# Graph attention, two layers: low one-hots on ScalarE, two columns and a vector in PSUM, and a message product in two halves

**Profiler page.** One profiled execution on the slowest core, in us unless ns is written; L12 is line 12 of the kernel. 1 busy time (PEld: TensorE's weight loads), 2 busy tenths in 40 slices (PEclk: granted clock), 3 DMA queues, 4 the chain that ended last, 5 costly groups with the idle time before them and its releaser, 6 DMA issues.

```text
span 3798.1 us, 54517 instructions
## 1 busy us (share of the span) xinstructions
PE 2276.7 (60%) x11461; PEld 1688.1 (44%) x11462; DVE 2214.1 (58%) x6391; ACT 1162.3 (31%) x2751; POOL 2036.7 (54%) x1970
## 2 busy tenths in 40 slices
PE   4556666666666666699344444444444447777776
PEld 2344444454444544587233323323333235666665
DVE  5456565665565656533365555555555575666666
ACT  0145554554555544344222222222222201111111
POOL 0255555555556555500477777766677725444443
PEclk9777888888888788799666666666667668888888
DMA  4666666666666666111577777777777765555655
GB/s 140 205 182 174 178 184 183 187 184 184 186 183 184 183 182 181 51 63 65 163 224 215 218 214 217 215 211 216 209 221 221 216 192 192 197 187 193 198 191 170
DMA packets 365788, 698.85 MB, mean 184 GB/s; under 512 B 77381, under 2 KB 247103, under 8 KB 365738
## 3 DMA queue, kind: packets, MB, share of 16 engines
q0 software_dynamic: 134784, 425.63, 38.0%
q1 hardware_dynamic: 220010, 255.75, 21.4%
q10 hardware_dynamic: 10944, 16.89, 1.2%
HBM read 597.23 MB, written 100.85 MB: 184 GB/s over the span
## 4 chain that ended last, share of the span: by engine, by line
PE 31%; another core or an unknown queue 28%; DVE 22%; issue 13%; DMA 2%; DVEq 2%; SPq 1%; ACT 1%; POOL 0%; ACTq 0%; POOLq 0%
PE ps_px L944 10%; DVE sb_score L1558 4%; PE ps_pa L957 3%; DVE sb_prod L1752 3%; PE ps_px L957 3%; PE ps_pn L1086 3%; PE ps_px L1037 2%; DVE sb_wide L1745 2%; PE ps_px L1048 2%; PE ps_pa L1127 2%; DVE sb_prod L1552 2%; DVE sb_wide L1567 1%; PE ps_px L920 1%; DMA sb_msg<-lo_rows 1%
## 5 line engine op out<-in xcount | busy, mean ns | idle before, releaser
L944 PE MATMUL ps_px<-sb_parts 128*128 x2430 | 460.1, 351 | 615.1 <-DVE sb_wide L1745 461.5
L944 PEld LDWEIGHTS ps_px<-sb_parts 128*128 128x128 bf16 x2430 | 278.1, 122 | 763.9 <-DVE sb_wide L1745 484.5
L823 POOL DMA_INDIRECT sb_ring<-proj_rows,sb_idx x324 | 362.6, 1119 | 459.9 <-issue 340.2
L823 POOL DMA_INDIRECT sb_ring<-kv_rows,sb_idx x324 | 320.9, 991 | 345.1 <-issue 214.6
L957 PE MATMUL ps_pa<-sb_wide,sb_onehot 128*128 128x264 f32 x864 | 299.4, 479 | 265.4 <-DVE sb_wide L1567 199.3
L823 POOL DMA_INDIRECT sb_parts<-kv_rows,sb_idx x324 | 314.9, 972 | 199.4 <-DVE sb_wide L1567 101.1
L944 PE MATMUL ps_px<-sb_parts,sb_xwm 128*128 x2430 | 400.2, 310 | 23.5 <-DMA sb_parts<-part_rows 16.3
L823 POOL DMA_INDIRECT sb_w<-narrow_rows,sb_idx x324 | 349.6, 1079 | 99.0 <-issue 98.7
L957 PE MATMUL ps_px<-sb_wide,sb_onehot 128*128 128x264 f32 x756 | 266.9, 487 | 223.5 <-DVE sb_wide L1567 173.1
L1745 DVE TENSOR_TENSOR sb_wide<-ps_px,sb_ring 128x516 f32<-128x516 f32 x162 | 109.9, 690 | 430.0 <-remote 424.2
L944 PEld LDWEIGHTS ps_px<-sb_parts,sb_xwm 128*128 128x128 bf16 x2430 | 271.0, 112 | 157.0 <-issue 58.4
(11 more groups left out here) (281 smaller groups left out, 4504.4 us busy)
## 6 DMA issues: line engine op xcount, KB each, us to landing
sb_bits<-dst_short SPq DMA_DIRECT2D x280, 192.0 KB
x_edges<-sb_ring SPq DMA_DIRECT2D x54, 768.0 KB
sb_slots<-x_edges SPq DMA_DIRECT2D x54, 768.0 KB
x_edges<-sb_slots SPq DMA_DIRECT2D x27, 768.0 KB
sb_w<-x_edges SPq DMA_DIRECT2D x27, 768.0 KB
sb_msg<-lo_rows SPq DMA_DIRECT2D x28, 576.0 KB
kv_rows<-sb_slots ACTq DMA_DIRECT2D x25, 256.0 KB, 2.8
sb_parts<-part_rows SPq DMA_DIRECT2D x28, 193.5 KB
```

Of the source, the lines that this page charges most:

```text
L823: pool.indirect_dma_start(out=out[:, i, :], out_offset=None, in_=rows, in_offset=bass.IndirectOffsetOnAxis(ap=idx[:, 2 * p + i:2 * p + i + ...
L944: mm = pe.matmul(into, hots_t[L][:, 2 * p + i, :], flat(visit_parts[:, bass.ds(parity, 1), a, 0:width]), start=(a == 0), stop=(a == 2))
```

**Timings so far.**

| what | value |
|---|---|
| median of 3 runs | 3816.65 us (3797.08 to 3823.5) |
| profiled execution: time, span | 3799.88 us, 3798.1 us |
| busy: PE, VectorE, ScalarE, GpSimd | 60%, 58%, 31%, 54% |
| 150 to 1500 us (pass one): VectorE, ScalarE, GpSimd busy | 792.05, 675.07, 793.10 us of 1350 |
| 1900 to 2950 us (pass two): VectorE, ScalarE, GpSimd busy | 603.26, 229.47, 736.79 us of 1050 |
| DMA in the two stretches: share of time, GB/s | 0.63, 184; 0.73, 217 |

**Computes.**

```python
# layer 0: attention over edges, 8 heads of 32, then an MLP
q, k, v = feat @ Wq.T + bq, feat @ Wk.T + bk, feat @ Wv.T + bv      # each (n, H, HD)
score = clip(einsum('ehd,ehd->eh', q[edge_dst], k[edge_src]) / sqrt(HD), -10, 10)
ex = exp(score - segment_max(score, edge_dst)[edge_dst])
alpha = ex / segment_sum(ex, edge_dst)[edge_dst]
wv = segment_sum(alpha[:, :, None] * v[edge_src], edge_dst).reshape(n, C)
x = feat + wv @ Wp.T + bp
h = gelu(layernorm(x, ln_g, ln_b) @ W1.T + b1) @ W2.T + b2
x0 = layernorm(feat + x + h)
# layer 1: additive attention, normalised over the SOURCE of each edge
z = leaky_relu((x0 @ W_s.T)[src] + (x0 @ W_t.T)[dst], 0.2)
e = z @ W_attn.T
alpha = exp(e - m[src]) / segment_sum(exp(e - m[src]), src)[src]
out = layernorm(x0 + segment_sum(x0[src] * alpha, dst) @ W_fc.T + b_fc)
```

**Patch.** In pass two the low one-hots, one VectorE comparison over 128 x 3840 elements, are made by ScalarE as Relu(1 - |iota - low|), tile by tile for the absolute value and six tiles at a time for the Relu. The two extra columns of a row go straight from PSUM and the gathered row into `low_dots`, without a copy through `zbuf`; the attention vector is read from PSUM; the product of high one-hots and exponentials is three instructions. In pass one the clip is a scalar_tensor_tensor with a tile of floors, and the message product of a pair is two instructions, one on either side of the score sums of a later pair.

```diff
             def denominators(v, g):
                 if g == 0:
                     pe.wait_ge(dv, v + 1)
+                pe.wait_ge(lo_hots, v * HALVES + g + 1 + HALVES)
                 for j in range(g * R, (g + 1) * R):
-                    mm = pe.matmul(pn[:, 0:3 * W], lo_hot[:, :, j], hi_ex[:, :, :, j].rearrange("p a n -> p (a n)"),
+                    mm = pe.matmul(pn[:, 0:3 * W], lo_hot[:, j, :], hi_ex[:, :, :, j].rearrange("p a n -> p (a n)"),
...
+            def low_onehots(t0, v, h):
+
+                act.wait_ge(lo_hots, v * HALVES + h + 1)
+                act.sem_inc(act_seen, 1)
+                for j in range(h * R, (h + 1) * R):
+                    ins = act.activation(lo_away[:, j, :], iota_b[:], ACT.Abs, bias=src_lon[:, bass.ds(t0 + j, 1)])
+                ins.then_inc(lo_far, 1)
+                act.wait_ge(lo_far, v * HALVES + h + 1)
+                act.sem_inc(act_seen, 1)
+                act.wait_ge(dpe, v * HALVES + h + 1)
+                act.activation(lo_hot[:, half(h), :], lo_away[:, half(h), :], ACT.Relu, bias=1.0, scale=-1.0).then_inc(lo_hots, 1)
...
+            def node_half(v, earlier=None):
+                if earlier is not None:
+                    fetch_low(earlier)
+                    t0, = value_low()
                 for h in range(HALVES):
+                    if earlier is not None:
+                        low_onehots(t0, earlier, h)
                     node_distances(1, v, h)
...
+            node_half(1)
+            score_exps(0)
+            with act.Fori(0, total - 2) as u:
+                node_half(act.snap(u + 2), u)
+                score_exps(act.snap(u + 1))
...
             def clipped(v, p):
                 dve.wait_ge(red1, v * PAIRS + p + 1)
-                dve.tensor_scalar(score[:, p % FLIGHT], score[:, p % FLIGHT], CLIP, -CLIP, ALU.min, ALU.max).then_inc(clp1, 1)
-
-            def messages(v, p):
+                dve.scalar_tensor_tensor(out=score[:, p % FLIGHT], in0=score[:, p % FLIGHT], scalar=CLIP,
+                                         in1=floor[:].rearrange("p (j h) -> p j h", j=2), op0=ALU.min, op1=ALU.max).then_inc(clp1, 1)
+
+            def messages(v, p, i):
 
                 dve.wait_ge(exp1, v * PAIRS + p + 1)
-                dve.tensor_tensor(sums_in[:, pair(p), 0:C].rearrange("p j (h d) -> p j h d", h=H),
-                                  kv_pairs[p][:, :, C:2 * C].rearrange("p j (h d) -> p j h d", h=H),
-                                  sums_in[:, pair(p), C:C + H].unsqueeze(3).broadcast_to([P, 2, H, HD]),
-                                  ALU.mult).then_inc(slots_free[0], 1)
+                at = 2 * (p % FLIGHT) + i
+                ins = dve.tensor_tensor(sums_in[:, at, 0:C].rearrange("p (h d) -> p h d", h=H),
+                                        kv_pairs[p][:, i, C:2 * C].rearrange("p (h d) -> p h d", h=H),
+                                        sums_in[:, at, C:C + H].unsqueeze(2).broadcast_to([P, H, HD]), ALU.mult)
+                if i:
+                    ins.then_inc(slots_free[0], 1)
...
+                    messages(v, p, 0)
                     if p + 4 < PAIRS or not last:
                         scores(*later(v, p + 4))
-                    messages(v, p)
+                    messages(v, p, 1)
...
-                if step == "low":
-                    t0 = visit_value(dve, "tile", v)
-                    dve.wait_ge(dpe, v * HALVES + HALVES)
-                    dve.tensor_tensor(lo_hot, low_iota, src_lob[:, bass.ds(t0, G)].unsqueeze(1).broadcast_to([P, P, G]), ALU.is_equal)
-                if step == "spread":
-                    done("part2")
+                if step in ("spread0", "spread1", "spread2"):
+                    a = int(step[-1])
+                    done(f"part{a}")
                     dve.wait_ge(dh, v + 1)
-                    dve.tensor_tensor(hi_ex, hi_hot.unsqueeze(1).broadcast_to([P, 3, W, G]),
-                                      ex_parts.unsqueeze(2).broadcast_to([P, 3, W, G]), ALU.mult).then_inc(dv, 1)
-
-            WEIGHED = {1: ["low"], 3: ["ex"], 4: ["part0"], 5: ["left1"], 6: ["part1", "high"], 7: ["left2", "part2", "spread"]}
+                    ins = dve.tensor_tensor(hi_ex[:, a], hi_hot, ex_parts[:, a].unsqueeze(1).broadcast_to([P, W, G]), ALU.mult)
+                    if a == 2:
+                        ins.then_inc(dv, 1)
+
+            WEIGHED = {2: ["high"], 3: ["ex"], 4: ["part0"], 5: ["spread0", "left1"], 6: ["part1"], 7: ["spread1", "left2"], 8: ["part2"], 9: ["spread2"]}
...
-                    dve.tensor_tensor(zbuf[:, pair(p), :], px[:, places(p), 0:CW], proj_slots(p)[:, :, 0:CW], ALU.add).then_inc(slots_free[1], 1)
+                    dve.tensor_tensor(zbuf[:, pair(p), 0:C], px[:, places(p), 0:C], proj_slots(p)[:, :, 0:C], ALU.add)
+                    dve.tensor_tensor(low_dots[:, :, 2 * p:2 * p + 2].rearrange("p c j -> p j c"), px[:, places(p), C:CW],
+                                      proj_slots(p)[:, :, C:CW], ALU.add).then_inc(slots_free[1], 1)
...
-                    dve.tensor_copy(low_dots[:, :, 2 * p:2 * p + 2].rearrange("p c j -> p j c"), zbuf[:, pair(p), C:CW])
                     for i in (0, 1):
-                        ins = dve.scalar_tensor_tensor(out=prod[:, p % 3, i * C:i * C + C], in0=zbuf[:, 2 * (p % FLIGHT) + i, 0:C], scalar=0.0, in1=attn_hi[:],
+                        ins = dve.scalar_tensor_tensor(out=prod[:, p % 3, i * C:i * C + C], in0=zbuf[:, 2 * (p % FLIGHT) + i, 0:C], scalar=0.0, in1=attn_high,
```

More of the change, by code:

```diff
@@ L123, in build @@
         eps = sb("eps", [P, 1])
+        floor = sb("floor", [P, 2 * H])
         ndst_f = sb("ndst_f", [P, TPAD])
@@ L128, in build @@
         src_hib = sb("src_hib", [P, TPAD], BF16)
-        src_lob = sb("src_lob", [P, TPAD], BF16)
+        src_lon = sb("src_lon", [P, TPAD])
         e_all = sb("e_all", [P, TPAD])
@@ L197, in build @@
         xt = tr
-        stats0 = sb("stats0", [P, NB, 6])
-        mv0 = sb("mv0", [P, NB, 2])
-        rstd0 = sb("rstd0", [P, 2, NB])
+        stats0 = prod[:, 2, 0:6 * NB].rearrange("p (s n) -> p s n", s=NB)
+        mv0 = prod[:, 2, 6 * NB:8 * NB].rearrange("p (s n) -> p s n", s=NB)
+        rstd0 = prod[:, 2, 8 * NB:10 * NB].rearrange("p (a s) -> p a s", a=2)
         normed = hn[:, 0]
@@ L259, in build @@
         pn = psum("pn", [P, 512])
+        attn_bank = pa[:, C:2 * C]
         def streamed(p):
@@ L282, in build @@
         moved_set = sem("moved_set")
-        acc_clear = sem("acc_clear")
         xt_in = [sem(f"xt_in{s}") for s in range(NB)]
@@ L292, in build @@
         gathered_x = {p: sem(f"gathered_x{p}") for p in range(PAIRS) if not streamed(p)}
-        idx_in = [[sem(f"idx_in{L}_{c}") for c in range(THIRDS)] for L in range(3)]
+        idx_in = [[sem(f"idx_in{L}_{c}") for c in range(THIRDS if L < 2 else 2)] for L in range(3)]
         pool_seen = sem("pool_seen")
@@ L332, in build @@
         dv = sem("dv")
+        lo_far = sem("lo_far")
+        lo_hots = sem("lo_hots")
         dh = sem("dh")
@@ L516, in build @@
         den_at = kv_at + G * P // 2 + 16
-        lo_hot = spare_b[:, 2 * den_at:2 * den_at + G * P].rearrange("p (n j) -> p n j", j=G)
-        low_iota = spare_b[:, 0:G * P].rearrange("p (n j) -> p n j", j=G)
+        lo_hot = spare_b[:, 2 * den_at:2 * den_at + G * P].rearrange("p (j n) -> p j n", j=G)
+        lo_away = spare_b[:, 0:G * P].rearrange("p (j n) -> p j n", j=G)
         hi_at = 2 * den_at + G * P
@@ L1351, in _ @@
                     act.copy(target[:, s, 0:C], px[:, s, C:2 * C]).then_inc(na, 1)
-            def node_half(v):
+            def low_onehots(t0, v, h):
[8 more added lines that the diff above has]
+                act.activation(lo_hot[:, half(h), :], lo_away[:, half(h), :], ACT.Relu, bias=1.0, scale=-1.0).then_inc(lo_hots, 1)
+            fetch_low, value_low = visit_registers(act, "act_low", "tile")
+            def node_half(v, earlier=None):
+                if earlier is not None:
+                    fetch_low(earlier)
+                    t0, = value_low()
                 for h in range(HALVES):
+                    if earlier is not None:
+                        low_onehots(t0, earlier, h)
                     node_distances(1, v, h)
@@ L1359, in node_half, with low_half @@
                 node_onehots(1, v, HALVES - 1)
+            def low_half(v):
+                fetch_low(v)
+                t0, = value_low()
+                for h in range(HALVES):
+                    low_onehots(t0, v, h)
             def score_exps(v):
@@ L1364, in score_exps @@
                 act.activation(ex_v, dots[:, 2], ACT.Exp, bias=shift[:, 0:1]).then_inc(den_ex, 1)
+            act.sem_inc(lo_hots, HALVES)
             node_half(0)
-            with act.Fori(0, total - 1) as u:
-                node_half(act.snap(u + 1))
-                score_exps(u)
+            node_half(1)
[3 more added lines that the diff above has]
+                score_exps(act.snap(u + 1))
+            low_half(visit_before(act))
```

(33 more changed lines are left out.)

**Forecast.** It took pass two's 45 us visits as set by GpSimd's thirty gathers and one hand-over. Pass two 50 us less and pass one some 20 less gave 3816 - 70 = 3745 us, range 3690 to 3805.

**Effect.** Slower: a run takes 1.6% more time than it did.

The changed kernel took 3865.53 us (median of 10 runs, 3848.06 to 3872.52), the kernel before 3802.18 us (10 runs, 3787.63 to 3823.5): a ratio of 1.0158, with a 95% interval of 1.0132 to 1.0185. It is slower by 1.6%, where it was forecast to be faster by 1.9%.

The account below looks back on a forecast made before the run.

Parts of the forecast that it names:

- 50 us off pass two: Pass two: GpSimd's gathers, slowed by VectorE instructions, speed up once low one-hots and column copies leave VectorE; 50 us less.
- some 20 off pass one: Pass one: the new clip removes most of the gathers' 24 us excess, the split message costs 7 us; some 20 us less.
- VectorE has time to spare, and what it spends counts only where it slows GpSimd: Pass two: VectorE had itself waited 15.34 us at the hand-over, so its work matters only through slowing GpSimd's gathers.
- only three stalls of a visit feel it: 7 us: Pass one: the split message costs VectorE 0.09 us a pair, of which a visit's three stalls feel 7 us.
- With the clip no longer a tensor-scalar, most of the gathers' excess in pass one goes: 24 us: Pass one: gathers' excess of 0.03 us x 810 = 24 us should mostly go with the changed 181 ns clip.
- Gathers slowed by the low one-hots get faster, 50 us: Pass two: gathers averaging 1.119 us in the ring speed up without VectorE's low one-hots and column copies; 50 us less.
- both sources that the prediction named: Pass two gather excess: a third from the low one-hots; of the rest, 20 us given to copies of two columns.
- the third that it kept for the product with the high one-hots: Pass two: a third of the gathers' excess, put down to the product with high one-hots, which stays, cut in three.
- The rival that was named: Pass two: low one-hots on ScalarE delay PE's denominators, 3 us in 27 visits, gathers still slowed; 3890 us; slower overall 0.10.

**Why the prediction was wrong.**

The change made the kernel 1.58% slower (3802 to 3866 us, 63 us). The prediction said 3745 us, 70 us less than the 3816 us it started from: 50 us off pass two and some 20 off pass one. By the traces pass one became 32 us longer and pass two 45. One cause is shown: splitting the message product of pass one cost 25 us. Of the rest, some 35 us in pass two, the parts are only bounded. Undone on the chip, one after the other:

1. **The message product of pass one in two instructions: 25 us.** With the product in one instruction again and all else as changed, the kernel took 3839 us (ratio 1.0092 instead of 1.0158), and pass one ended at 1571.7 us as before the change, not at 1603.1. The two intervals do not touch.
2. **The product of high one-hots and exponentials ending at pair 9 instead of pair 7.** Back at pair 7 it gave 11 us by the ratios (1.0129, its interval overlapping that of the change) and 16 us by single traces, so its share in this change is likely and not shown. With the low one-hots on VectorE, late product and early high one-hots (pair 2 instead of 6) together cost 87 us of pass two: 1432 us with them, 1345 us with the steps of the weights where they had been.
3. With the split, the late product and the columns all undone, and the low one-hots still on ScalarE, 0.55% or 21 us remains (3821 us; the interval, 0.25 to 0.85%, leaves out nought); the product's place and the columns together are then 14 us, with intervals that overlap. With the split undone, all weights' steps and the low one-hots where they had been, 0.38% remains (3817 us). No single cause of this rest was isolated.

**"VectorE has time to spare, and what it spends counts only where it slows GpSimd": this step failed, and with it the sum.** The prediction saw VectorE idle for 15 us of a visit and took its own work as nearly free. It had the split's price by the pitches, 0.09 us a pair, and then let only three stalls of a visit feel it: 7 us. Measured from start to start, the whole product holds VectorE 0.60 us and a half 0.33 us, so the price is 0.06 us a pair, 24 us for 405 pairs, and undoing the split gave back 25 us. All or nearly all of it is felt, where the prediction let 7 us be felt. (With the halves side by side pass one ended 18 us late, so in that one trace 6 to 13 us hang on the place of the first half.) What fits this is that VectorE stands, then works pairs off back to back while GpSimd waits for the slots that they free, so that each pair's delay lies in that burst: GpSimd's waits for the message product over the whole of pass one went from 315 to 344 us. The Trainium skill, page "VectorE: DVE Perf Modes", section "The TRN2 errata — SBUF-src ops pay a fixed extra latency per instruction", gives a fixed cost of 58 cycles at 0.96 GHz for a VectorE instruction that reads SBUF, an estimate of 60 ns, and advises tiles of at least 512 elements; the trace agrees with its 0.06 us.

**"With the clip no longer a tensor-scalar, most of the gathers' excess in pass one goes: 24 us": this failed.** The clip itself fell from 181 to 164 ns. The gathers that it was to relieve took 991 and 972 ns before and 997 and 969 ns after, so no run shows the 24 us. What makes the excess is open.

**"Gathers slowed by the low one-hots get faster, 50 us": the mechanism was right, the gain was not.** The gathers of pass two into the ring fell from 1119 to 960 ns, and GpSimd was busy 103 us less between 1900 and 2950 us (736.79 to 633.79). But its waits for VectorE rose from 97 to 223 us in the same stretch. A faster engine in front of a hand-over waits there. The relief itself was larger than forecast. GpSimd's busy time by the number of gathers, over 1900 to 2950 us, is 1.074 us before and 0.955 after; with the copies of the columns and the attention vector in SBUF back it is 0.985 and 0.992 in two kernels, and with the low one-hots back on VectorE, the copies still gone, 1.001 and 1.012. So both sources that the prediction named are there (the copies are not told from the vector), and of the third that it kept for the product with the high one-hots, cut in three, little is left: 0.955 is close to its 0.95 us. The prediction had seen in the profile that VectorE got its rows only 3.3 us after GpSimd paused, and did not ask what set that moment. The traces do not say it either.

**The rival that was named had the wrong culprit.** It had TensorE wait ahead of the denominators, then for the next target rows, 3 us in each of 27 visits, and came to 3890 us. The wait is there, and grew, but pass two lost 45 us and not 81, and 25 us of the loss lie in pass one, which it did not foresee: that its total is within 25 us of the 3866 measured is luck. Its culprit was the low one-hots on ScalarE. Moved back to VectorE with the rest as changed, they made the kernel slower still: 3910 us, with TensorE idle for 431 us ahead of the denominators instead of 236. What held the denominators was VectorE's third part of the product: in 24 of 27 visits TensorE began 0.14 us after it ended, with ScalarE's first low one-hots ended 2 to 33 us before. TensorE's program runs in order, so whatever waits for the next expansion waits for it too: TensorE stood 13.64 us before one such product, and ScalarE 13.34 us behind TensorE.

**What the prediction did not weigh at all was the places of the steps.** It counted the product as work "which stays, cut in three". In the kernel before, the product ended at pair 7, and TensorE waited 86 us for it in pass two; after, it waited 236. At pair 9 the product stands behind the row sum of pair 10: with the low one-hots on VectorE that sum came late, and in one visit VectorE could have made the third part at 2410 and made it at 2420, behind an 8.87 us wait for something else. In the kernel before VectorE did not wait at that pair at all; its waits lay at the first pair of a visit (13.7 of 19.1 us on average), and after the change they are spread over all pairs (23.8 us). How much of pass two's 45 us that is stays open: with the low one-hots on VectorE and all steps back in their places TensorE's wait was 229 us, almost as after the change, and pass two 32 us shorter.

The columns straight from PSUM and the attention vector in PSUM moved pass two by 3 us in one pair of traces (1377 against 1374 us, with them and without) and by 12 us in another, both with the product back at pair 7 (1362 against 1350 us); neither is more than single traces scatter.

**What to carry to other kernels.**

Idle time of an engine is not spare time if the engine works in bursts between hand-overs: price an added instruction in full (0.06 us x 405 here), and discount it only where the trace shows the wait behind it shrinking by as much. When work is moved or cut, ask of each piece not only how long it takes but behind which wait it now stands in program order, and who queues behind its consumer; a product of 0.55 us stood here behind a wait of 8.87 us that was none of its own. A speed-up of one side of a hand-over is worth nothing until it is shown what releases the other side.

**What the runs showed of the hardware.**

A wait that the profile puts down to "remote" need not be the landing of data. With the product's three parts at pair 7 the timeline of VectorE has this:

```profile
2527.31 0.19 DVE L1765 TENSOR_TENSOR sb_parts<-sb_parts 128x30 f32<-128x30 f32 x1
2535.77 0.38 DVE L1761 CAST sb_parts<-sb_parts 128x30 bf16<-128x30 f32 x1 [8.27 <-remote]
```

The cast waits for one semaphore, which the instruction just before it on the same engine raises when it is done. That instruction ended at 2527.50, and the cast began 8.27 us later. Beside such stretches GpSimd kept issuing a gather every 1.25 us, and the semaphore records of all engines, landings included, came one by one, mostly about 0.70 us apart. Several stretches ended 2 to 3 us after GpSimd paused (the long one of the kernel before: last issue ended at 2192.17, row sum at 2195.42), but not all: this cast began while gathers were still issued. The 15.34 us wait of the kernel before looks to be of this kind: TensorE had ended those expansions at 2178.66 and the row sum began at 2195.42, while the records of landings elsewhere in that trace lie some 2 to 5 us behind the issue of their gathers. That updates of semaphores are served late while gathers are dense is what these records look like; no run here took the gathers away or spaced them, so it is not shown. What limits both passes is thus still open, and with it why faster gathers gave nothing that can be counted on.
